# Value products of the last two attention layers: two pairs of key tiles every fourth step instead of one pair every second step

## The edit

In layers 2 and 3 TensorE now issues the products of two pairs behind each other at every eighth point (every fourth step), for steps i - 3 and i - 1, and the last two pairs behind the loop.

```diff
                         for m, tile in enumerate(tiles_at(point)):
                             entry.turn()
                             max_tile(s, layer, AHEAD + tile)
-                            if point % 4 == 1 and m == 0 and i:
-                                mix23(s, i - 1)
+                            if point % 8 == 1 and m == 0 and i:
+                                for pair_end in (i - 3, i - 1):
+                                    mix23(s, pair_end)
...
                 if layer >= 2:
-                    mix23(s, STEPS[layer] - 1)
+                    for pair_end in (STEPS[layer] - 3, STEPS[layer] - 1):
+                        mix23(s, pair_end)
```

## What the kernel has to compute

```
layer 2:  Q,K,V = xt@Wq+bq, xt@Wk+bk, xt@Wv+bv
          A = softmax(Qh Kh^T / sqrt(16)) ;  Y = A Vh ;  out = xt + Y@Wo + bo
layer 3:  xn = group_norm(x) ;  q,k,v = split(w_qkv xn + b_qkv)
          weight = softmax(q^T k / sqrt(16)) ;  a = weight v ;  out = x + w_proj a + b_proj
```

## Where the time went without the edit

| | before |
|---|---|
| time, median of 2 runs | 777.8 us (776.63 to 778.96) |
| the profiled execution: time, span of its slowest core | 775.02 us, 773.1 us |
| spans of the 8 cores | 766.9 to 773.1 us |
| TensorE matmuls (PE) | 663.6 us, 86% |
| VectorE (DVE) | 523.1 us, 68% |
| ScalarE (ACT) | 431.2 us, 56% |
| row maxima, L1345, 512 of them | 324.3 us busy, mean 682 ns |
| value products, L658, 1024 matmul records | 139.0 us busy |
| score matmuls, L601, 512 of them | 175.2 us busy |
| maximum matmuls, L490, 512 of them | 202.0 us busy |

### One profiled run, no edit

How to read it: one execution, slowest core, us unless ns; L and a number is a source line. 1 busy time by engine, 2 the same in 40 slices (tenths; PEclk the granted TensorE clock), 3 DMA queues, 4 the chain that set the end, 5 groups by cost and what they waited for, 6 DMA issues and landing times.

```text
span 773.1 us, 8654 instructions; the slowest of 8 cores (766.9 to 773.1 us)
## 1 busy us (share of the span) xinstructions
PE 663.6 (86%) x3230; PEld 228.8 (30%) x3230; DVE 523.1 (68%) x917; ACT 431.2 (56%) x552; POOL 99.6 (13%) x91
## 2 busy tenths in 40 slices
PE   5569985998893887899799999679999849999997
PEld 4235443332230221232232233123233212323222
DVE  2772362468573788579598877659886828898661
ACT  3334263477683233577466757446657717667583
POOL 0450041005050000013000202100011300001000
PEclk9859998899997668999899999979999969999998
DMA  4000049009349000019200002910000940000000
GB/s 137 1 0 0 1 55 109 0 1 119 44 58 107 1 0 1 0 27 117 23 0 2 6 1 32 120 15 1 4 2 1 118 46 1 3 4 1 1 28 27
DMA packets 13497, 23.50 MB, mean 30 GB/s; under 512 B 3088, under 2 KB 3216, under 8 KB 13328
## 3 DMA queue, kind: packets, MB, share of 16 engines
q1 hardware_dynamic: 13456, 22.96, 22.6%
HBM read 2.65 MB, written 1.05 MB: 5 GB/s over the span
## 4 chain that ended last, share of the span: by engine, by line
PE 63%; DVE 13%; DMA 10%; issue 7%; ACT 4%; POOL 3%; SPq 0%; ACTq 0%; DVEq 0%; POOLq 0%
PE mix_ps L658 14%; PE side_ps L490 13%; PE score_ps L601 11%; DMA k_rows<-k_l 8%; DVE row_max L1345 6%; PE score_ps L593 4%; PE mix_ps L629 4%; PE side_ps L419 3%; DVE probs L1478 2%; PE score_ps L587 2%; PE side_ps L426 2%; PE side_ps L466 2%; PE mix_ps L647 2%; DMA q_rows<-max_rows 1%; ACT probs L1180 1%
## 5 line engine op out<-in xcount | busy, mean ns | idle before, releaser
L1345 DVE TENSOR_REDUCE row_max<-side_ps 128x1 f32<-128x512 f32 x512 | 324.3, 682 | 110.8 <-PE side_ps L490 109.9
L1186 ACT ACTIVATE probs<-score_ps 128x1024 f32<-128x1024 f32 x256 | 250.6, 1021 | 139.7 <-PE score_ps L601 139.5
L490 PE MATMUL side_ps<-k_rows,q_rows 96*128 96x512 bf16 x512 | 202.0, 398 | 48.9 <-DMA k_rows<-k_l 36.1
L601 PE MATMUL score_ps<-q_rows,k_rows 98*128 98x512 bf16 x512 | 175.2, 387 | 6.7 <-DMA q_rows<-max_rows 4.9
L1180 ACT ACTIVATE probs<-probs,row_shift 128x1024 f32<-128x1024 f32 x80 | 91.5, 1145 | 109.2 <-DVE probs L1478 109.2
L658 PE MATMUL mix_ps<-probs,v_pad 128*32 128x512 f32 x1024 | 139.0, 615 | 0.6 <-ACT probs L1186 0.6
L1478 DVE TENSOR_SCALAR_CACHE_REDUCE probs<-score_ps 128x1024 f32<-128x1024 f32 x80 | 97.0, 1219 | 49.2 <-PE score_ps L593 37.9
L490 PEld LDWEIGHTS side_ps<-k_rows,q_rows 96*128 96x128 bf16 x512 | 50.0, 98 | 213.6 <-DVE row_max L1345 111.7
L593 PE MATMUL score_ps<-k_rows,q_rows 96*128 96x512 bf16 x256 | 74.6, 414 | 11.1 <-issue 7.6
L601 PEld LDWEIGHTS score_ps<-q_rows,k_rows 98*128 98x128 bf16 x512 | 49.9, 99 | 69.8 <-issue 19.3
L960 POOL TENSOR_TENSOR y<-y,xn 128x512 f32<-128x512 f32 x12 | 15.2, 1269 | 255.8 <-ACT xn L1084 255.8
(11 more groups left out here) (130 smaller groups left out, 476.3 us busy)
## 6 DMA issues: line engine op xcount, KB each, us to landing
q_rows<-q_h SPq DMA_DIRECT2D x18, 256.0 KB, 6.0
k_rows<-k_h SPq DMA_DIRECT2D x18, 256.0 KB, 9.3
q_rows<-q_m SPq DMA_DIRECT2D x12, 256.0 KB, 13.1
k_rows<-k_m SPq DMA_DIRECT2D x12, 256.0 KB, 16.0
q_rows<-q_l SPq DMA_DIRECT2D x6, 256.0 KB, 13.4
k_rows<-k_l SPq DMA_DIRECT2D x6, 256.0 KB, 17.1
weights_sb<-weights SPq DMA_DIRECT2D x1, 1232.0 KB, 10.5
x_in<-x SPq DMA_DIRECT2D x2, 512.0 KB, 5.5
```

Source lines behind the costliest of these rows:

```text
L490: pe.matmul(tile[:, :], q_rows[s][0:SPLIT, h, chunk(c)], k_rows[s][0:SPLIT, h, keys], start=True, stop=True).then_inc(S["max_tile"], 1)
L601: ins = pe.matmul(tile[:, HALVES[j]], k_rows[s][0:SHIFT, h, chunk(c)], q_rows[s][0:SHIFT, h, HALVES[u % 2]], start=True, stop=True)
L1186: act.activation(probs[:, n % RING, :], score_ps[n % 2][:, :], ACT.Exp, scale=SCALE[layer]).then_inc(S["probs_ready"], 1)
L1345: vec.tensor_reduce(row_max[s][:, i:i + 1], tile[:, :], AX.X, ALU.max).then_inc(S["max_taken"], 1)
```

## A guess before measuring

TensorE was taken to set the pace, VectorE close behind through three maximum banks. About +5 us over some 50 cycles, less 1 to 2 us in the final stretch, gave net +1 to +3 us: 779 us, 80% range 768 to 793.

## Timing with the edit

The edit cost 2.3% of the run time.

The kernel became slower: the ratio to the kernel before is 1.0231, 95% interval 1.0167 to 1.0295, about 18 us. That it is slower is clear; that it is slower by more than 2% is not, since the interval begins at 1.7%. The median over all runs is 799.25 us (792.01 to 803.13, 11 runs) against 784.28 us (775.73 to 849.69, 10 runs). In some executions of either kernel the cores of one die show a lower granted clock and longer spans; the ratio leaves such executions out, and since the profiled one after the change (803.63 us) is of that kind, the traces are compared on core 2 of the other die. Its mean granted clock is 0.941 after and 0.939 before, and its span went from 767.1 to 780.2 us.

A forecast was written before the change was run, and what follows sets the result against it.

The forecast's parts named there:

- TensorE sets the pace before the change: Last two layers: TensorE sets the pace at 2.84 us for two steps, with VectorE following closely.
- Joining saves at most 0.24 us of switching per pair: TensorE's switch in and out of the four-strip fp32 form: at most about 0.24 us saved per pair, 15 us over 64.
- The loop through the three maximum banks: VectorE's row maxima around a burst: 2.69 us to the first tile, 3.1 us for five reductions, 5.79 us a cycle.
- the two effects about cancel: Last two layers: switching saved against VectorE's idling; 0.1 us more a cycle, +5 us over some 50; net +1 to +3.
- The final stretch without maxima: End of the products, where no row maxima remain: it was to give back 1 to 2 us.
- Waits for k_rows transfers absorb gains: Two waits for k_rows transfers, part of 36.1 us, were to absorb gains ahead of them rather than pass them on.
- The strongest way to slower: VectorE without backlog beside splits and normalisation: each burst starves it a full microsecond, some 20 us lost, 797 us; chance 0.14.

The follow-up runs named there:

- single order: The kernel before the change, with one value product every second step in the last two layers: 784.28 us median.
- joined order: The changed kernel, with two value products behind each other every fourth step, against the kernel before: 799.25 us median, ratio 1.0231.

## Review

### Why the prediction was wrong

The change makes two value products behind each other every fourth step, and it cost 2.3% (1.0231, interval 1.0167 to 1.0295, about 18 us). The forecast was 779 us, no change, with a range up to 793.

**The main cause** is that the double burst starves the engines behind TensorE, ScalarE above all. TensorE can be only two score tiles ahead of the exponentials; in a burst of 1.85 us in place of 0.99 it makes none, and ScalarE then idles for 2.02 us. When it resumes, two exponentials (1.94 us) must be done before TensorE may write the last score tile ahead of the next burst. With that tile (0.98 us to the burst), the burst (1.85) and the refill behind it (1.08) the cycle of four steps closes at 5.90 us (measured 5.91), where two cycles of 2.84 had been enough. Shown by runs: with exponentials over half of the columns joining cost 0.9% in place of 2.3%, and the cycle fell to 5.75 us. With the row maxima shortened instead the cycle stayed at 5.91 us and joining still cost 1.7%. With both shortened joining cost 0.1%, within the error of the runs, and the cycle fell to TensorE's own 5.44.

VectorE is the second cause, starved in the same way through the three maximum banks: its loop is just 0.16 us shorter in the cycles where it has only row maxima, and it is the longer one where it has small operations besides. In the traces (median of eight cores, first to last product) joining cost 15.7 us; 8.5 with the exponentials short, 11.8 with the maxima short, nothing with both. One part stays open: between the products that have the other image's work in between, joining cost 3.4 us, and still 3.6 with both relieved.

Point by point:

- *TensorE sets the pace before the change, 2.84 us for two steps.* Right. With shorter exponentials and shorter maxima the single order stayed at 2.84.
- *Joining saves at most 0.24 us of switching per pair.* Right: the burst takes 1.85 us, and with both consumers relieved four steps took 5.44 us against 5.68. The Trainium skill, TensorEngine Tiling (Array Packing), Key Properties, says that a change of tiling mode drains TensorE; the 0.24 us that go with one change fewer into the four-strip form and back agree with it, though they also hold what a change between bf16 and fp32 may cost, which no run here separates.
- *The loop through the three maximum banks closes at 5.79 us.* Right, measured 5.75 us once the exponentials were out of the way.
- *Hence +0.1 us a cycle, +5 us over some 50 full cycles, and the two effects about cancel.* This step failed. It asked which buffer limits TensorE's lead over VectorE and never put the same question to ScalarE: the exponentials weren't in the sum at all. Summed in the same way ScalarE's loop through its two score tiles closes at 5.90 us (1.94 for two exponentials, 0.05 and 0.98 to the burst, 1.85 for it, 1.08 to refill a tile). It overrides the other, and such a cycle costs 0.23 us more in place of 0.1. Only 19 of the 64 bursts on core 2 stand in such cycles. In seven more VectorE has small operations besides (a split, or closing a unit of maxima): those went to 6.33 to 6.35 us from 5.69 to 6.11 and cost 2.7 us in sum, to the 3.5 us of the nineteen.
- *The final stretch without maxima gives back 1 to 2 us.* Wrong in sign, from the same omission: exponentials pace that stretch, 4 x 0.97 us for four steps, and stopping them for each burst took four steps from 4.17 to 5.03 us; with short exponentials the joined order took 4.17 and the single one 3.93. From step 40 of the last turn to its last product core 2 needed 35.8 us in place of 30.7.
- *Waits for k_rows transfers absorb gains.* Seen where there was a gain, and more than absorbed: with both consumers relieved the joined order reached the wait near 603 us 0.85 us earlier and left it 0.51 us later (13.23 us of waiting against 11.87). In the changed kernel itself the three waits shrank only from 36.1 to 34.3 us on core 2, so they took up little of the loss.
- *The strongest way to slower: VectorE starved where it also does splits and normalisation, 797 us.* The time was nearly that, the route only in part: in the seven cycles where VectorE has small operations besides, joining cost 2.7 us and with short maxima 0.5, about a sixth of the loss; in the whole time relieving VectorE alone took 0.6 points off the 2.3%, which is within the error, and relieving ScalarE alone 1.4. That the total came near 797 us is luck.

The same trace could have told it. Before the change ScalarE, busy 56% of the span, looked far from any limit; but its idle time came in one piece around each product, the sign of a consumer that a longer product starves longer (timeline of the kernel before, core 2):

```profile
641.40 1.06 PE L658 MATMUL mix_ps<-probs,v_pad 128*32 128x512 f32 x8
...
643.48 1.94 ACT L1186 ACTIVATE probs<-score_ps 128x1024 f32<-128x1024 f32 x2 [0.91 <-PE score_ps L601]
...
644.24 1.06 PE L658 MATMUL mix_ps<-probs,v_pad 128*32 128x512 f32 x8
```

The Trainium skill, Perfetto Trace Analysis, Optimization Strategy, says that a gap that repeats on the engine that should be saturated can mean that there is too little SBUF or PSUM for the next tile; the gaps of 0.29 and 0.58 us in front of the weight loads of the changed kernel's score matmuls (654.72 and 655.63 us on core 2), each released by an exponential of two tiles back, agree. A third score tile was not tried; the kernel's PSUM tiles are four banks of scores, three of maxima and one of products.

### What to carry to other kernels

Before lengthening a burst on the engine that sets the pace, list every consumer that it feeds and, for each, how many buffers it may run ahead; then sum each loop: the work that must be done with the buffers full, the burst, and the refill. The longest loop is the new cycle, whatever the busy share of the engine behind it: here 5.90 us through the two score tiles of an engine that was busy for 56% of the span, and 5.75 through the three maximum banks of one busy for 68%. Then look for the stretches where a consumer has other work besides, since there its loop is longer. A saving on the pacing engine is worth having only if all of those loops stay below it. When an experiment shortens one engine's work, time the same edit on the kernel before as well: short row maxima made the joined order 3.5% faster, and yet 2.9% was a gain of the single order too.

### What the runs showed that was not expected

- Shorter operations ran at the pace of what TensorE delivered. An exponential over 512 columns in place of 1024 took 0.60 us in place of 1.02, and two of them started at the closest 0.48 us apart in place of 0.90; mostly they started 0.65 us apart (1.25 us for two), as the score tiles came. A row maximum over 256 columns in place of 512 took 0.42 us in place of 0.68, with starts 0.33 us apart where two followed closely in place of 0.60, but mostly 0.44 (0.86 us for two).
- Short row maxima were worth 2.9% on the kernel before (0.9711), although 2.84 us a cycle stayed. On core 2 some 10 of the 21 us came ahead of the first value product of layer 2 (10 of 19 us on the joined order), where the first maxima stand beside the score work of layer 1. A part of these 10 us is the clock: ahead of the first product core 2 had its granted clock at half for 54.6 us before and for 44.4 with short maxima, and its matmuls were busy for 35.8 and 24.0 us of that, which by itself makes some 6 us (an estimate: half of the difference). Where the rest goes was not followed.
- With both consumers relieved the joined order had the shorter cycle, and the time was the same: it gained 4.6 us in the 19 cycles with only row maxima and 0.9 in the seven with small operations besides, and lost 1.9 us from step 40 of the last turn on and 3.6 where the other image's work lies between the products (medians of eight cores, one pair of traces). What costs the last two was not followed.
- A starved consumer can cost clock as well. In the changed kernel TensorE waited 1.26 us for a row maximum just ahead of one double burst, on all eight cores. On five of them the granted clock fell to half there, and the burst took 3.48 us in place of 1.85 (core 1); on the other three the clock stayed up.
